# Paged attention: the new keys of four heads turned together, their value products in row groups

**Trace summary.** One profiled execution on the slowest core, in us unless ns is written; L12 is line 12 of the kernel. 1 busy time (PEld: TensorE's weight loads), 2 busy tenths in 40 slices (PEclk: granted clock), 3 DMA queues, 4 the chain that ended last, 5 costly groups with the idle time before them and its releaser, 6 DMA issues. The chain is left out here.

```text
span 1894.7 us, 35463 instructions
## 1 busy us (share of the span) xinstructions
PE 1741.9 (92%) x11016; PEld 1511.2 (80%) x11016; DVE 1061.7 (56%) x2851; ACT 1001.5 (53%) x2501; POOL 459.0 (24%) x388
## 2 busy tenths in 40 slices
PE   3897999999998899999868999998999999989999
PEld 3786888888887688888668888888888888867775
DVE  8303321233124567777667877777777777834442
ACT  2223222222222256666568888888888888832210
POOL 1012211121201146665422222222222222212220
PEclk9998999999999999999989999999999999989999
DMA  7521011100110333444487777777777777465411
GB/s 235 179 89 62 2 60 61 61 33 28 61 56 23 119 100 123 125 125 127 133 293 248 264 259 256 245 251 263 249 256 255 256 246 256 159 179 178 133 44 44
DMA packets 232477, 290.65 MB, mean 153 GB/s; under 512 B 19018, under 2 KB 175082, under 8 KB 232426
## 3 DMA queue, kind: packets, MB, share of 16 engines
q1 hardware_dynamic: 213994, 222.89, 37.2%
q0 software_dynamic: 18432, 67.12, 10.0%
HBM read 237.43 MB, written 50.41 MB: 152 GB/s over the span
## 5 line engine op out<-in xcount | busy, mean ns | idle before, releaser
L1465 PE MATMUL p_val<-probs_t,vals 128*128 128x128 f32 x2560 | 330.7, 277 | 0.0
L1465 PEld LDWEIGHTS p_val<-probs_t,vals 128*128 128x128 f32 x2560 | 309.1, 193 | 0.0
L1400 DVE CUSTOM_DVE_ANT_0 probs<-p_score,mask 128x544 f32<-128x544 f32 x256 | 184.8, 722 | 107.7 <-issue 107.7
L1450 PE MATMUL p_turn<-cst,probs 128*128 128x128 f32 x1024 | 160.6, 280 | 54.6 <-ACT probs_t L1339 46.9
L1331 ACT ACTIVATE probs<-probs,low 128x544 f32<-128x544 f32 x256 | 191.4, 747 | 33.1 <-DVE low L1400 24.0
L1326 ACT ACTIVATE wo_hi<-keys 128x544 fp32r<-128x544 f32 x256 | 166.9, 652 | 42.9 <-PE p_score L1442 34.7
L1388 DVE TENSOR_TENSOR wo_lo<-keys,wo_hi 128x544 fp32r<-128x544 f32 x256 | 184.0, 719 | 0.0
L1450 PEld LDWEIGHTS p_turn<-cst,probs 128*128 128x128 f32 x1024 | 111.2, 141 | 85.3 <-issue 73.3
L1339 ACT ACTIVATE probs_t<-p_turn 128x640 f32<-128x640 f32 x256 | 175.5, 686 | 3.4 <-remote 2.4
L649 DVE SCALAR_TENSOR_TENSOR probs<-p_score,cst 128x512 f32<-128x512 f32 x16 | 11.1, 692 | 295.7 <-PE p_score L742 295.7
L450 PE MATMUL p_tile<-w_hi,y_hi 128*128 128x512 f32 x384 | 158.8, 414 | 6.2 <-ACT v_out L974 3.8
(11 more groups left out here) (208 smaller groups left out, 4057.0 us busy)
## 6 DMA issues: line engine op xcount, KB each, us to landing
keys<-in_k_pages SPq DMA_DIRECT2D x512, 128.0 KB, 2.8
qk_new<-stage SPq DMA_DIRECT2D x80, 256.0 KB, 2.3
x_res<-qk_new SPq DMA_DIRECT2D x32, 512.0 KB, 3.4
o_new<-x_res SPq DMA_DIRECT2D x32, 512.0 KB
w_raw<-in_w_vkq_t SPq DMA_DIRECT2D x12, 1024.0 KB, 5.6
w_raw<-in_w_qkv_t SPq DMA_DIRECT2D x10, 1024.0 KB, 8.3
toep<-kpad SPq DMA_DIRECT2D x32, 256.0 KB, 5.0
w_raw<-in_w_dense_t SPq DMA_DIRECT2D x8, 1024.0 KB, 5.3
```

The lines of the kernel that those rows point to most:

```text
L1400: v.tensor_tensor_reduce(out=probs[:, i % 4, :], in0=p_score[:, i % 2, FROM:FROM + KEYS], in1=mask[:, i // HK, :], scale=1.0, scalar=3e38, ...
L1450: pe.transpose(p_turn[:, n, :], probs[:, i % 4, n * P:(n + 1) * P], ident)
L1465: mm = pe.matmul(p_val[:, i % 2, 0:P], vals[:, slot, n, cols], probs_t[:, i % 2, n, :], start=(n == 0), stop=(n == 4))
```

**Starting point.**

| | before |
|---|---|
| time, median of 3 runs | 1896.45 us (1891.25 to 1897.92) |
| profiled execution | 1896.52 us, span 1894.7 us |
| TensorE busy | 1741.9 us, 92% |
| VectorE, ScalarE busy | 1061.7 us, 1001.5 us |
| TensorE, ScalarE, VectorE busy from 1200 to 1300 us | 93.89%, 85.42%, 78.90% |
| granted TensorE clock there | 1.00 |
| ScalarE copies of the value products (x256) | mean 267 ns |

**Reference program.**

```python
B, S, D, HQ, HK = 32, 32, 128, 32, 8       # 4 query heads share a key head
PAGES, PSIZE, NPP = 64, 32, 16             # 16 pages of 32 keys: 512 cached keys
kc = k_cache[block_table].reshape(B, 512, HK, D)
vc = v_cache[block_table].reshape(B, 512, HK, D)
k_all = concatenate([kc, k], axis=1)       # 512 cached keys and 32 new ones
v_all = concatenate([vc, v], axis=1)
scores = einsum('bqhd,bkhd->bhqk', q, k_all) * SCALE
scores = where(valid, scores, -1e30)       # cached keys beyond the length
probs = softmax(scores)
o = einsum('bhqk,bkhd->bqhd', probs, v_all)
```

**Change tried.** The new keys now stand before the cached ones for odd heads and after them for even ones, so that the new keys of two heads lie side by side. Each head turns its 512 cached keys alone (four transposes). After the fourth head two products with the identity turn the 2 x 64 columns of four heads' new keys into one 128 by 128 block, through the same bank; ScalarE copies it, and four products of 32 rows each add the new keys' part to four banks, one for each head. ScalarE copies the four heads' values at once. Scores take three banks, of which neighbouring heads share the middle one. The page numbers are bounded once on VectorE and no longer at each load.

```diff
-        probs_t = sb("probs4_t", [P, 2, 5, P])
-        p_score = ctx.enter_context(nc.psum_tensor("p4_score", [P, 2, 2 * E], F32))
-        p_turn = ctx.enter_context(nc.psum_tensor("p4_turn", [P, 8, P], F32))
-        p_val = ctx.enter_context(nc.psum_tensor("p4_val", [P, 2, E], F32))
+        probs_t = sb("probs4_t", [P, 2, 4, P])
+        probs_nt = sb("probs4_nt", [P, 2, P])
+        p_score = ctx.enter_context(nc.psum_tensor("p4_score", [P, 3 * E], F32))
+        p_turn = ctx.enter_context(nc.psum_tensor("p4_turn", [P, 4, P], F32))
+        p_val = ctx.enter_context(nc.psum_tensor("p4_val", [P, NEW, E], F32))
...
+        ENDS = (slice(0, LONG), slice(SHORT, KEYS))
+        MIDDLES = (slice(LONG, KEYS), slice(0, SHORT))
...
-                nc.scalar.activation(probs_t[:, i % 2, :, :], p_turn[:, 0:5, :], ACT.Copy).then_inc(turned_taken, 1)
+                nc.scalar.activation(probs_t[:, i % 2, :, :], p_turn[:, :, :], ACT.Copy).then_inc(turned_taken, 1)
+
+            def take_turned_new(m, q):
+                n = m * QUADS + q
+                act.wait_ge(new_turned, n + 1)
...
+                nc.scalar.activation(probs_nt[:, q % 2, :], p_turn[:, 0, :], ACT.Copy).then_inc(new_taken, 1)
+
+            def take_values(m, q):
+                n, slot, half = m * QUADS + q, q // 2, q % 2
+                act.wait_ge(new_done, n + 1)
...
+                nc.scalar.activation(half_heads(outs, slot, half).rearrange("p (h n) -> p h n", h=NEW), p_val[:, :, 0:P],
+                                     ACT.Copy).then_inc(out_ready, 1)
+
+            def late(m, i):
+                take_turned(m, i)
+                if i % NEW == NEW - 1:
+                    take_turned_new(m, i // NEW)
+
+            def later(m, i):
+                if i % NEW == NEW - 1:
+                    take_values(m, i // NEW)
 
             def body(m, first):
                 for i in range(RB):
                     split_hi(m, i)
                     step_of(m, i - 2, first, exponent)
-                    step_of(m, i - 4, first, take_turned)
-                    step_of(m, i - 5, first, take_values)
+                    step_of(m, i - 4, first, late)
+                    step_of(m, i - 5, first, later)
...
(TensorE)
+                three_pass(pe, score_at(i % 2, end), hi, lo, k_hi[:, i % 2, end], k_lo[:, i % 2, end], True, True)
+
+                if not (isinstance(r, int) and r < 1):
+                    pe.wait_ge(masked, r)
+                three_pass(pe, score_at(i % 2, middle), hi, lo, k_hi[:, i % 2, middle], k_lo[:, i % 2, middle], True,
+                           True).then_inc(scores_done, 1)
 
             def transposes(m, i):
                 r = m * RB + i
                 pe.wait_ge(probs_ready, r + 1)
                 if not (isinstance(r, int) and r < 1):
                     pe.wait_ge(turned_taken, r)
+                if i % NEW == 0 and not (isinstance(r, int) and r < NEW):
+                    pe.wait_ge(new_taken, m * QUADS + i // NEW)
                 for n in range(4):
-                    pe.transpose(p_turn[:, n, :], probs[:, i % 4, n * P:(n + 1) * P], ident)
-                pe.transpose(p_turn[:, 4, :], probs[:, i % 4, KEYS - P:KEYS], ident).then_inc(turned, 1)
+                    at = i % 2 * S + n * P
+                    mm = pe.transpose(p_turn[:, n, :], probs_of(i)[:, at:at + P], ident)
+                mm.then_inc(turned, 1)
+
+            def transpose_new(m, i):
+                if i % NEW == NEW - 1:
+
+                    pe.wait_ge(turned_taken, m * RB + i + 1)
+                    for a in range(2):
+                        mm = pe.matmul(p_turn[2 * a * S:2 * (a + 1) * S, 0, :], probs[:, (i // 2 - 1 + a) % 4, CACHE:CACHE + 2 * S], ident,
+                                       start=True, stop=True)
+                    mm.then_inc(new_turned, 1)
...
(values)
-                if not (isinstance(r, int) and r < 2):
-                    pe.wait_ge(out_ready, r - 1)
-                cols = slice(k * D, (k + 1) * D)
-                for n in range(5):
-                    mm = pe.matmul(p_val[:, i % 2, 0:P], vals[:, slot, n, cols], probs_t[:, i % 2, n, :], start=(n == 0), stop=(n == 4))
+                if h == 0 and not (isinstance(n, int) and n < 1):
+                    pe.wait_ge(out_ready, n)
+                for c in range(4):
+                    mm = pe.matmul(p_val[:, h, 0:P], vals[:, slot, c, k * D:(k + 1) * D], probs_t[:, i % 2, c, :],
+                                   start=(c == 0), stop=False)
                 mm.then_inc(val_done, 1)
+                if h == NEW - 1:
+                    pe.wait_ge(new_taken, n + 1)
+                    for a in range(NEW):
+                        at = slice(a * S, (a + 1) * S)
+                        mm = pe.matmul(p_val[:, a, 0:P], vals_new[at, slot, q % 2, :], probs_nt[at, q % 2, :], start=False, stop=True)
+                    mm.then_inc(new_done, 1)
 
             def body(m, first):
                 for i in range(RB):
                     scores(m, i)
                     step_of(m, i - 2, first, transposes)
                     step_of(m, i - 3, first, values)
+                    step_of(m, i - 2, first, transpose_new)
```

More of the change, by code:

```diff
@@ L72 @@
 C_KEYPOS = C_CAUSAL + S
-C_PART = C_KEYPOS + KEYS
+C_PART = C_KEYPOS + S + KEYS
 C_COLS = C_PART + 1
@@ L91, in constants @@
     c[:, C_CAUSAL:C_CAUSAL + S] = np.where(np.arange(S)[None, :] <= (p % S)[:, None], 0.0, -BIG)
-    c[:, C_KEYPOS:C_KEYPOS + CACHE] = np.arange(CACHE)
-    c[:, C_KEYPOS + CACHE:C_PART] = -BIG
+    c[:, C_KEYPOS:C_PART] = -BIG
+    c[:, C_KEYPOS + S:C_KEYPOS + S + CACHE] = np.arange(CACHE)
     c[:, C_PART] = p
@@ L834, in __init__ @@
         self.rows_now = sb("rows_now", [P, 2, NPP // 4], I32)
-        self.keys_0 = sb("keys_0", [P, NPP + 1, HK, S])
+        self.keys_0 = sb("keys_0", [P, NPP + 2, HK, S])
         sem = lambda name: ctx.enter_context(nc.semaphore(name))
@@ L845, in page_numbers @@
         return nc.values_load_multi_w_load_instructions(self.pages[0:1, bass.ds(b * NPP, NPP)], engines=(mybir.EngineType.SP,),
-                                                        min_val=0, max_val=PAGES - 1)[1]
+                                                        min_val=0, max_val=PAGES - 1,
+                                                        skip_runtime_bounds_check_because="make_rows bounds the table on the chip")[1]
     def load_keys(self, sp, numbers, which, keys, done, k_pages):
         for j in which:
-            sp.dma_start(keys[:, j, :, :].rearrange("p h s -> p (h s)"),
+            sp.dma_start(keys[:, j + 1, :, :].rearrange("p h s -> p (h s)"),
                          k_pages[bass.ds(numbers[j], 1), :, :].rearrange("o d n -> (o d) n")).then_inc(done, 16)
@@ L855, in make_rows @@
         v.wait_ge(self.table_in, 16)
+        v.tensor_scalar(self.pages[:, :], self.pages[:, :], 0, PAGES - 1, ALU.max, ALU.min).then_inc(self.pages_ready, 1)
+        v.wait_ge(self.pages_ready, 1)
         v.tensor_copy(self.pages_f[:, :], self.pages[:, :]).then_inc(self.pages_ready, 1)
-        v.wait_ge(self.pages_ready, 1)
+        v.wait_ge(self.pages_ready, 2)
         for q in range(4):
@@ L955, in _ @@
             _loop(sp, 2, PAIRS - 1, lambda m: body(m, False, False))
-            sp.wait_ge(tables.table_in, 16)
+            sp.wait_ge(tables.pages_ready, 1)
             tables.load_keys(sp, tables.page_numbers(nc, 0), range(NPP), tables.keys_0, tables.kq_in_0, io["k_pages"])
@@ L1170, in cached_attention @@
         KW = HK * S
-        keys = (tables.keys_0, sb("keys_1", [P, NPP + 1, HK, S]))
-        vals = sb("vals", [P, 2, NPP // 4 + 1, HK * D])
+        NEW = 4
+        keys = (tables.keys_0, sb("keys_1", [P, NPP + 2, HK, S]))
+        vals = sb("vals", [P, 2, NPP // 4, HK * D])
+        vals_new = sb("vals_new", [P, 2, HK // NEW, D])
         queries, outs = x_res[:, 0:2, :], x_res[:, 2:4, :]
@@ L1179, in cached_attention @@
         len_f = sb("len4_f", [P, B])
-        mask = sb("mask", [P, 2, KEYS])
-        probs = sb("probs4", [P, 4, KEYS])
+        mask = sb("mask", [P, 2, S + KEYS])
+        probs = sb("probs4", [P, 4, 2 * KEYS])
         low = sb("low", [P, 4])
@@ L1210, in cached_attention @@
         turned_taken = sem("turned4_taken")
-        rows_cleared = sem("rows_cleared")
+        new_turned = sem("new4_turned")
+        new_taken = sem("new4_taken")
         val_done = sem("val4_done")
+        new_done = sem("new4_done")
         out_ready = sem("out4_ready")
@@ L1224, in cached_attention @@
         LAST = B // 2 - 1
-        A_PAGES = 9
-        A_KEYS = A_PAGES * PSIZE
-        FROM = E - A_KEYS
+        QUADS = RB // NEW
+        LONG, SHORT = 9 * PSIZE, 8 * PSIZE
+        HAS = (slice(1, NPP + 2), slice(0, NPP + 1))
+        ENDS = (slice(0, LONG), slice(SHORT, KEYS))
+        MIDDLES = (slice(LONG, KEYS), slice(0, SHORT))
+        FROM = (E - LONG, E + KEYS - LONG)
```

(76 more changed lines are left out.)

**After the run.** Change in run time: +2.9%.

| | before | after |
|---|---|---|
| time, median | 1895.48 us (8 runs, 1891.25 to 1899.48) | 1951.27 us (8 runs, 1946.85 to 1954.78) |
| ratio, 95% interval | | 1.0292 [1.0276, 1.0307] |
| profiled execution, span | 1896.52, 1894.7 us | 1949.02, 1947.2 us |
| value products, first to last start | 966.0 to 1668.1 us | 966.2 to 1719.4 us |
| TensorE, ScalarE, VectorE busy, 1200 to 1300 us | 93.89%, 85.42%, 78.90% | 87.39%, 75.25%, 72.10% |

The change is 55.8 us slower. The stage of the change begins at the same time as before and ends 51.3 us later, of 52.5 us by which the span grew, so the loss lies there. All three engines of the ring are less busy than before: it is waiting, not work.

A forecast was written before the change was run, and what follows sets the result against it. The prediction took the ring of TensorE, VectorE and ScalarE in paged attention as the bound: 54 us of standing less 26 us of credit, about 28 us net slower, hence 1924 us, range 1893 to 1950.

The forecast's parts named there:

- the ring: In the paged-attention stage TensorE, VectorE and ScalarE wait on one another in turn, 2.74 us for each of 256 head steps.
- That TensorE would stand there: Before the new transpose, TensorE waits for ScalarE's copy about 0.85 us once in four heads, 64 times: 54 us slower.
- ScalarE would wait for the new block and lose its lead: After each new transpose starts late, ScalarE waits about 0.5 us for it; no separate cost in the sum.
- The credit set against the stand: In the attention stage, overlap and today's waits taken up together save about 0.4 us per four heads, 26 us.
- waits of today: TensorE's existing waits for ScalarE's copy, 38.1 us in most of the stage, partly taken up by shorter copies and slack.
- the small products overlap: On TensorE, small records overlapping in their row or column groups would save up to about 0.7 us per four heads.
- the shared score bank's wait is covered: Before the scores, the wait on the preceding masking looks covered, as that masking is done before the next scores start.
- The other side: Small products overlap fully, the stand falls into idle time: 0.5 us less per four heads, about 1864 us; faster: chance 0.17.

**Why the direction was right and the size wrong.**

**The main cause.** The change turns the new keys of four heads through the one bank that the ordinary transposes use, so TensorE must wait, once in four heads, until ScalarE has copied the last head out of it; that copy comes behind the masking and the exponential of the scores that TensorE has just made. TensorE stood 1.04 us before each new transpose (46.7 us in 45 groups). The kernel before with this wait added and nothing else took 1950.61 us, as slow as the change with 1951.27 us; the change with the block turned in the spare columns of another bank, and so without this wait, took 1894.91 us, level with before (1894.71 us).

**That TensorE would stand there, for about 54 us: right, in part by luck.** The prediction set a chain of masking, exponential and copy, some 2.15 us with the shorter copy, against about 1.3 us of work for TensorE: a stand of 0.85 us in each of 64 groups of four heads, 54 us. The added wait alone cost 55.9 us, and turning the block in another bank took 56.4 us off the change. But the 0.85 us was read from one head, and the groups are of two kinds. In two groups of each iteration the chain did take 2.16 and 2.13 us (medians); TensorE's work lasted longer than 1.3 us there (in one group 1.53 us, 1293.86 to 1295.39, after a wait of 0.39 us), and it stood only 0.29 and 0.48 us before the new transpose. In the other two VectorE began masking late, the chain took 3.67 and 3.88 us, and TensorE stood 1.48 and 1.78 us. These two hold four fifths of the standing. The prediction also said that ScalarE would wait for the new block and lose its lead, without a price: ScalarE waited 0.58 us for each block, and the step with the new transpose grew by 1.21 us (2.45 to 3.66 us), more than the mean stand. What the rest of it is made of was not tried.

**The credit set against the stand: the step that failed.** The prediction took 26 us off the 54 us, for the overlap of the small products and for waits of today that shorter copies and the new slack would take up, and so came to 28 us net. This credit did not come. The change with the block turned in another bank keeps the small products and the shorter copies and loses the wait: it took 1894.91 us against 1894.71 us before. The change itself, with the credit, was as slow as the wait alone without it (1951.27 and 1950.61 us). Neither part of the credit shows in the trace of the kernel with the other bank. TensorE was busy for 557.4 us from 1000 to 1600 us, before for 556.8 us. It stood 42.3 us before its transposes from 900 to 1500 us (31.3 us before the ordinary ones, 11.0 us before the new ones), before 42.0 us. That kernel's own new wait for the masking, these 11.0 us, would come to some 15 us in all 64 groups; whether a part of the credit is hidden there was not tried, but all of it would still be short of 26 us.

**That the small products overlap: right, but hardly any time is saved.** Eight records of the four row groups took 0.50 us from first start to last end, where eight full ones took 1.06 us. In the kernel after:

```profile
1200.34 1.06 PE L1503 MATMUL p_val<-probs_t,vals 128*128 128x128 f32 x8
...
1201.32 0.31 PEld L1510 LDWEIGHTS p_val<-probs_nt,vals_new 32*128 32x128 f32 x8
1201.32 0.50 PE L1510 MATMUL p_val<-probs_nt,vals_new 32*128 32x128 f32 x8
...
1201.76 0.40 PE L450 MATMUL p_score<-wo_hi,q_hi 128*128 128x288 f32 x1
...
1205.52 1.06 PE L1503 MATMUL p_val<-probs_t,vals 128*128 128x128 f32 x8
...
1206.33 0.38 PE L450 MATMUL p_score<-wo_hi,q_hi 128*128 128x288 f32 x1
```

With 0.28 us for a last record, starts are 0.03 us apart and no longer 0.11 us; the four records of the two column groups, 0.44 us, lie 0.05 us apart. The page "TensorEngine Tiling (Array Packing)" of the Trainium skill says under Key Properties that different tiles of the array can work in parallel; this trace agrees, with 0.50 us against 1.06 us. But the small records have gaps before and behind them: with them the next scores start 1.42 us after the first value record (1200.34 to 1201.76), without them 0.81 us (1205.52 to 1206.33). So they cost 0.61 us, about 0.2 us of it before the first and 0.2 us behind the last. The new transposes, where nothing has to be waited for (in the kernel with the other bank), cost 0.55 us in the same way, 1.36 us (1249.79 to 1251.15) against 0.81 us. Per four heads, 12 records at 0.11 us went (1.32 us) and 1.16 us came: 0.16 us less, some 10 us in 64 groups by this estimate, where the prediction allowed up to 0.7 us in four heads.

**Why even real savings count only in part.** Taking two records of 0.11 us from every head of the kernel before, 56 us in all, brought 19 us, while its wait for ScalarE's copies rose from 38.1 to 63.7 us in 600 us. So TensorE's records set the pace only in part, though it was 93.89% busy from 1200 to 1300 us; the chain through masking, exponential and copy sets much of it.

**That the shared score bank's wait is covered: right.** The kernel before with that wait and order alone took 1894.79 us against 1894.71 us.

**The other side.** A faster kernel of 1864 us needed the stand to fall into idle time that the ring has anyway, and the small products to overlap fully. The wait alone cost 56 us, and the overlap saved hardly any time.

**What to carry to other kernels.**

When a new step borrows a buffer that circulates in a ring, write down which copy frees the buffer, and follow that engine's program order back: if the copy sits behind work on what the waiting engine has just produced, the engine's lead is lost each time. Price the whole step that grows by it, and not only the waiting engine's idle time; a place nobody else uses, even spare columns of a bank with another rhythm, was worth 56 us here. Read that copy's chain from every kind of step in the loop, and not from one: here it took some 2.15 us in half of the groups and 3.7 to 3.9 us in the others. Price small records that overlap from the last full record before them to the first behind them: their own 0.50 us became 0.61 us more on TensorE, which with the like cost of the new transposes took back nearly the whole saving. Records taken off the busiest engine count only as far as it, and not a chain around it, sets the pace: a third of the time taken out came back.

**What was not expected of the hardware.**

In some heads VectorE and ScalarE start long after the scores that they wait for, both at the same moment, while TensorE's own records run on. In the kernel after, in the timeline:

```profile
1204.44 1.37 POOL L1290 DMA_INDIRECT vals<-in_v_pages,rows_now  x1 [0.31 <-issue]
...
1204.72 0.28 PE L452 MATMUL p_score<-wo_hi,q_lo 128*128 128x256 f32 x1
...
1205.05 0.63 PE L1480 MATMUL p_turn<-cst,probs 128*128 128x128 f32 x4
...
1206.12 0.94 POOL L1290 DMA_INDIRECT vals<-in_v_pages,rows_now  x1 [0.30 <-issue]
1206.19 0.66 ACT L1339 ACTIVATE wo_hi<-keys 128x544 fp32r<-128x544 f32 x1 [1.29 <-PE p_score L452]
1206.20 0.72 DVE L1428 CUSTOM_DVE_ANT_0 probs<-p_score,mask 128x544 f32<-128x544 f32 x1 [1.20 <-issue]
```

Masking starts 1.48 us after the start of the last score record; in another head of the same kernel it was 0.34 us (1293.19 to 1293.53). In the kernel before this happens in four of 16 heads, those around GpSimd's gathers of values: medians of 0.90 to 1.73 us there, 0.32 to 0.54 us in the others. In the kernel after it was 0.59 to 2.07 us in the same four heads and 0.32 to 0.71 us in the others. In the last iteration no gather runs at the last two of these heads, and masking was prompt there in both kernels (0.32 and 0.33 us). That fits the gathers as the cause, but it was not tried.

The late masking is in the kernel before as well, so it is not what the change added; the added wait turns it into standing time. The fourth new transpose of an iteration, after such a head, waited 1.78 us on the mean, and 0.70 us in the last iteration, where masking was prompt. What the wait would cost without late masking was not tried.
